# Second stage of a two-layer attention kernel: the order of the turns, projections and copies in every second slot

## The edit

On TensorE, `half_turn` moves behind `turn_p`, and `gates` behind `project_qk`. On ScalarE, the copies of the turned queries and keys (`qk_over`) go ahead of the copy of the turned tokens (`half_over`), and the copy of the projection (`raw_over`) ahead of the GELUs. The instructions themselves, their tiles and their waits stay as they are. Only the slots with a `first` half have another order.

```diff
@@ TensorE, one slot
                 if second is not None:
                     ups(second)
-                if first is not None:
-                    half_turn(first)
                 if s == 1:
                     first_turn(LAST_LANE)
                 if now is not None:
                     turn_p(now)
+                if first is not None:
+                    half_turn(first)
                 if s == 0:
                     heads_out(LAST_UNIT)
                 attention(3)
                 if second is not None:
                     down(second)
-                if first is not None:
-                    gates(first)
                 attention(4)
                 if third is not None:
                     project_qk(third, s)
+                if first is not None:
+                    gates(first)
@@ ScalarE, one slot
                 if now is not None:
                     exps(now)
+                if after is not None:
+                    qk_over(after)
                 if first is not None:
                     half_over(first)
-                if after is not None:
-                    qk_over(after)
                 attention(1)
...
                 attention(4)
+                if third is not None:
+                    raw_over(third)
                 if first is not None:
                     gelus(first, (0, 1))
-                if third is not None:
-                    raw_over(third)
                 attention(5)
```

## The computation

```python
x = x + attn(_layernorm(x))                # first stage: 16 heads of 8, causal, sequences of 512, rotary
x = x + ffn(_layernorm(x))                 # second stage, DEPTH = 2 layers:
def _layer(x, ...):
    h = shift_token(x)
    q, k, v = jnp.split(h @ wqkv, 3, axis=-1)       # 8 heads of 64
    q = l2norm(q) * qs
    k = l2norm(k) * ksc
    q, k = rotary_xpos(q, k)
    o = local_attention(q, k, v)                    # window of 64, softmax
    x = x + o @ wo
    h = shift_token(x)
    h = layernorm(h) * lg + lb
    a, g = jnp.split(h @ w1 + b1, 2, axis=-1)
    return x + (a * gelu(g)) @ w2 + b2
```

## The kernel as it stood

| | |
|---|---|
| median of 3 runs | 328.41 us |
| profiled execution | 328.54 us, span 326.8 us (slowest core) |
| TensorE matmul busy | 282.9 us, 87% |
| VectorE busy | 232.1 us, 71% |
| ScalarE busy | 223.7 us, 68% |
| GpSimd busy | 188.4 us, 58% |
| chain that ended last | PE 36%, ACT 24%, DVE 15%, issue 11% |

### Its profile

How to read it: one execution, slowest core, us unless ns; L and a number is a source line. 1 busy time by engine, 2 the same in 40 slices (tenths; PEclk the granted TensorE clock), 3 DMA queues, 4 the chain that set the end, 5 groups by cost and what they waited for, 6 DMA issues and landing times.

```text
span 326.8 us, 7168 instructions; the slowest of 8 cores (322.0 to 326.8 us)
## 1 busy us (share of the span) xinstructions
PE 282.9 (87%) x2495; PEld 175.6 (54%) x2495; DVE 232.1 (71%) x855; ACT 223.7 (68%) x447; POOL 188.4 (58%) x209
## 2 busy tenths in 40 slices
PE   8967898999869789988889989989899899898674
PEld 3424443343434234566556767757667666666563
DVE  6766898898877355897787676766857857866344
ACT  6333056767636777876789699698797897795711
POOL 6438124583322799859878669669667866910000
PEclk9997569999998999999999999999999999999989
DMA  6415356544302000111011011101101111112000
GB/s 137 142 66 156 95 152 175 170 118 118 120 3 98 4 0 1 35 35 38 6 39 33 7 40 34 36 7 37 36 4 40 35 24 36 34 37 48 10 24 16
DMA packets 15457, 18.32 MB, mean 56 GB/s; under 512 B 5284, under 2 KB 11057, under 8 KB 15421
## 3 DMA queue, kind: packets, MB, share of 16 engines
q1 hardware_dynamic: 15421, 17.86, 20.4%
HBM read 10.87 MB, written 2.10 MB: 40 GB/s over the span
## 4 chain that ended last, share of the span: by engine, by line
PE 36%; ACT 24%; DVE 15%; issue 11%; POOL 7%; SPq 3%; DMA 3%; ACTq 0%; POOLq 0%
ACT PX L1266 6%; PE ps L466 5%; PE ps L633 5%; PE ps L575 4%; DVE ps L921 4%; PE ps L750 3%; DVE PX L985 3%; PE ps L684 3%; PE ps L648 3%; DMA X<-in_x 2%; ACT L1162 2%; PE ps L526 2%; PE ps L668 2%; ACT L1306 2%; ACT G L1306 2%
## 5 line engine op out<-in xcount | busy, mean ns | idle before, releaser
L921 DVE CUSTOM_DVE_ANT_0 ps<-ps,causal 128x512 f32<-128x512 f32 (+3 forms) x128 | 59.4, 520 | 13.4 <-PE ps L529 8.9
L1486 POOL TENSOR_TENSOR inv<-ss,nhalf 128x16 f32<-128x16 f32 x16 | 46.9, 2929 | 1.3
L1502 POOL TENSOR_TENSOR RS<-RAW,rot 128x512 f32<-128x512 f32 x32 | 41.2, 1291 | 1.8 <-ACT RAW L1256 1.7
L1266 ACT ACTIVATE PX<-PX,nm 128x128 f32<-128x128 f32 x128 | 39.1, 390 | 0.0
L546 PE MATMUL ps<-QA,KA 128*128 128x512 bf16 (+3 forms) x128 | 33.8, 313 | 3.9 <-ACT PT L1220 2.1
L529 PE MATMUL ps<-KA,QA 96*128 96x512 bf16 (+1 forms) x112 | 31.3, 336 | 5.0 <-DVE nmax L921 4.5
L1220 ACT ACTIVATE opened<-ps 128x512 f32<-128x512 f32 (+1 forms) x48 | 23.3, 533 | 13.1 <-PE ps L546 12.8
L985 DVE CUSTOM_DVE_ANT_0 PX<-ps,band 128x128 f32<-128x128 f32 x128 | 28.2, 285 | 5.6 <-PE ps L668 5.5
L633 PE MATMUL ps<-wqkv,ZT 128*128 128x512 f32 x64 | 30.8, 603 | 0.9 <-ACT ZT L1231 0.9
L1220 ACT ACTIVATE PT<-ps 128x512 f32<-128x512 f32 (+1 forms) x48 | 23.1, 533 | 11.8 <-PE ps L546 11.3
L1256 ACT COPY RAW<-ps 128x1024 f32<-128x1024 f32 x16 | 16.2, 1012 | 16.9 <-PE ps L633 16.9
(11 more groups left out here) (152 smaller groups left out, 705.1 us busy)
## 6 DMA issues: line engine op xcount, KB each, us to landing
V_even<-V_odd SPq DMA_DIRECT2D x32, 130.0 KB, 2.4
QA<-parts SPq DMA_DIRECT2D x24, 96.0 KB
KA<-parts SPq DMA_DIRECT2D x24, 96.0 KB
wqkv<-in_wqkv SPq DMA_DIRECT2D x2, 768.0 KB, 4.2
parts<-opened SPq DMA_DIRECT2D x2, 384.0 KB, 2.6
parts<-opened SPq DMA_DIRECT2D x6, 128.0 KB
w<-in_w SPq DMA_DIRECT2D x1, 682.0 KB
X<-in_x SPq DMA_DIRECT2D x2, 256.0 KB, 5.9
```

What stands on the lines that cost most here:

```text
L921: ins = v.tensor_tensor_reduce(for_max(x)[:, c0:c0 + w], for_max(x)[:, c0:c0 + w], causal[:, S - w:S], -1.0, -NEG, ALU.add, ALU.min, nmax[ ...
L1266: ins = a.activation(PX[:, h * P:(h + 1) * P], PX[:, h * P:(h + 1) * P], ACT.Exp, bias=nm[:, h:h + 1], scale=-1.0)
L1486: g.tensor_tensor(inv[m % 2][:, :], ss[:, :], nhalf[:, :], ALU.pow).then_inc(inv_ready, 1)
L1502: ins = g.tensor_tensor(turned[:, w, :, :, :], by_half[:, w, :, :, :], table[:, w, :, :].unsqueeze(1).to_broadcast([P, H2, 2, E2 // 2]), A ...
```

## A guess before measuring

The prediction took ScalarE to set the pace in odd slots carrying a half. Its terms, 5 x 0.65 - 0.6 - 0.4 + 0.9 = 3.15 us, gave 331.6 us, range 328.8 to 334.0.

## On the chip

Run time went up by 0.69%.

The changed kernel takes 331.99 us (median) against 328.54 us; the ratio is 1.0069, 95% interval 1.004 to 1.0098: slower by about 2.3 us (0.0069 x 328.5), between 1.3 and 3.2 us. The ratio leaves out the runs in which the cores of one die ran long at a lower clock, while the medians count them; so the two medians stand further apart than the ratio says. The profiled execution took 331.28 us, the span of its slowest core is 329.6 us (326.8 before).

The account below looks back on a forecast made before the run.

Parts of the forecast that it names:

- the new order brings the turn of the exponentials nothing in a usual slot: TensorE, usual odd slots: its 0.88 us wait for tokens hides behind the exponentials, so their turn already starts on time.
- The cost per usual slot, 0.65 us: Slots 3 to 11: GELUs end last, so the third gate chunk and ScalarE's next work come 0.65 us later per slot.
- How I split it: ScalarE, usual odd slots: copy of the turned exponentials 0.35 us late, plus another 0.3 us waiting to copy the projection.
- Slots 3 and 13: Tokens come so late that ScalarE waits over 0.9 us; the new order gives back about 0.6 and 0.4 us.
- Slot 15: No query copies fill the gap, so ScalarE's copy of the turned exponentials starts 0.9 us later.
- The way to the other side, GpSimd's rotation as the hidden pace: Projection's copy 1.4 us earlier starts the rotation earlier; half passing through in five slots gives 325.0 us; faster by over 0.3%: 0.12.

## Afterwards

### Why the prediction was right, and where it was off

**Direction and size.** I forecast 331.6 us, up 3.15 us. The kernel came to 331.99 us, by the ratio up 2.3 us; the ratio is the fair measure of the change, and by it the forecast rise was some 0.9 us too large. The main cause stood in the forecast: in each odd slot ScalarE's table load and GELUs came to stand behind a longer row of TensorE work. After the exponentials TensorE turns them, turns the tokens and projects, and ScalarE copies the projection before it starts on the GELUs. ScalarE waits 0.45 and 0.25 us instead of 0.22 us, and its squares begin 8.62 us after the first exponential instead of 8.20. In slots 5 to 11 this is 0.41 to 0.49 us per pair of slots (the odd slot and the even one behind it), 1.73 us in all. With the tokens' turn put back ahead of the exponentials' everywhere, and the projection still ahead, the pair of slots 9 and 10 took 23.65 us against 23.72 changed and 23.31 before. So in these slots 0.34 of the 0.41 us comes from the early projection with the early copies of queries and keys; these copies alone, with nothing else changed, give 0.20. The moved turn adds 0.07 there.

**That the new order brings the turn of the exponentials nothing in a usual slot: right.** It starts 2.50 us after the first exponential in both kernels.

**The cost per usual slot, 0.65 us: mechanism right, size too large.** It measured 0.41 to 0.49. I added whole row durations (1.09 us for the turn of the exponentials, then the tokens' turn), but the next work on TensorE starts 0.93 and 0.22 us after the start of the one ahead (238.29, 239.22, 239.44 us in the changed kernel), since a row's duration contains the tail of the pipeline. Counted from the first exponential, the copy of the turned exponentials came 0.23 us late (240.10 - 235.79 against 238.78 - 234.70), not 0.35.

**How I split it: wrong in one point.** I charged half of it to ScalarE's late copy of the turned tokens, which makes the copy of the turned exponentials behind it late. With the tokens' turn put back in all slots that wait was gone, and the pair still took 23.65 us against 23.72: the copy of the projection waited 0.73 instead of 0.25 us. The two waits lie on one chain, and its end is the projection. I had also left out that the projection must wait for the key copy. With the projection alone moved ahead, this wait made the pair 1.14 us longer (24.45 us) and all pairs together 5.9 us longer; the kernel came out 2.45% slower, and its profile has clock falls in the middle of the stage besides.

**Slots 3 and 13: right that they fare better than the others, but not why.** I forecast a net +0.05 and -0.4 us; they took 0.33 and 0.49 us less. The copies of queries and keys placed first, with nothing else changed, give 0.35 and 0.56 us. In slot 3 the early projection takes this back, and the moved turn of the tokens restores it: with all turns put back slot 3 took 24.12 us, against 24.06 before and 23.73 changed. So the moved turn, which the forecast credited with 0.6 us in slot 3, is worth 0.39 us there with the projection ahead; with gates and projection in the old order it costs 0.48 (24.19 against 23.71). In slot 13 it costs 0.06 us (20.22 against 20.16), and the gain is the copies'.

**Slot 15: size.** This slot has no copies of queries and keys to fill the time. Forecast +0.9 us, measured +0.66 at full clock. With this one turn put back, the stretch to the end fell from 24.51 to 23.87 us. The ratio went from 1.0069 to 1.0039, a step that the intervals (1.004 to 1.0098, 1.0006 to 1.0072) do not separate.

**What the sum left out: the clock in the last slots.** At full clock the changes sum to +1.57 us. The other 0.7 us of the 2.3 is what the comparison shows beyond that sum. In the profiled runs the work from slot 15 to the end took 26.4 to 26.7 us on the four cores whose clock fell in it, against 24.51 at full clock; before, such cores took 24.5 to 24.6, and 25.1 where it fell later. The clock stood at its lower level for 6.8 us on each of the four, and for 3.4 us on each core that fell before the change. With the last slot's turn alone put back it was 3.4 us again, on the two cores that fell, with 24.5 and 24.7 us. So the moved turn in the last slot costs about 2 us on a core whose clock falls there, not 0.66. That this makes up all of the 0.7 us was not isolated. In the runs behind the ratios the slowest core's mean granted clock was 0.958 in the changed kernel, and 0.963 with the one turn or with all turns put back, which points the same way. The forecast's 3.15 us lies nearer the result than the changed slots alone would put it (+1.57 us), because too large terms stood in for this one; that part is luck.

**The way to the other side, GpSimd's rotation as the hidden pace: no.** The projection's copy came earlier as forecast, 5.57 us after the first exponential instead of 7.15 (241.85 - 234.70), and GpSimd's rotation with it, 6.66 us instead of 8.25. The pair of slots became 0.41 us longer all the same. These rows of GpSimd show it, first before (first exponential at 234.70), then after on a core with full clock (235.50):

```profile
242.95 2.37 POOL L1491 TENSOR_TENSOR RC<-RAW,rot 128x1024 f32<-128x1024 f32 x1 [3.18 <-ACT RAW L1256]
242.16 2.35 POOL L1491 TENSOR_TENSOR RC<-RAW,rot 128x1024 f32<-128x1024 f32 x1 [1.61 <-ACT RAW L1256]
```

The Trainium skill, ScalarE: Activation LUTs, What ACT_TABLE_LOAD costs, gives 1283 ns for a table load; the trace agrees with 1.28 us. It adds a drain of about 1380 ns to each switch; here the load began 0.02 us after the copy ahead of it had ended and the GELU 1.29 us after the load's start, so the measurement decides, and no such drain lies in these waits.

### What to carry to other kernels

Swapping two pieces of work on one engine pays only if the piece now in front could have started earlier; look for what released it before counting the wait ahead of the other. Then follow the moved piece to its reader: work put ahead of a table load, or behind a copy that frees its banks, hands its own wait to all that follows. When adding pipelined TensorE work, count from start to start, and put no extra TensorE work on the path in a slot where the clock may fall.

### What the hardware showed unexpectedly

The parts of a reordering do not add. In the pair of slots 9 and 10 the copies of queries and keys alone cost 0.20 us, the projection alone 1.14, the turns with ScalarE's copies 0.75; all together cost 0.41. So the early projection, dear by itself, gives 0.34 us back once turns and copies are moved.

A clock fall in the last slot can last twice as long when one turn of two matmuls moves: 6.8 us on all six fallen cores with the moved turn in slot 15, 3.4 us on all eight without it.

The place of a clock fall differs between cores that run the same program. With the turns and copies moved and the gates still ahead of the projection, the time from slot 3's first exponential to slot 5's took 24.19 us on seven cores and 25.81 us on core 1, where a window shows a granted clock of 0.71:

```profile
168.00:173.00 5.00, 5.00 (x40) 2.95 (x39) 1.78 (x5) 3.40 (x5) 0.76 (x1) 0.71 0.04 8
```

Such falls in the middle of the stage, which cost 1.4 to 1.7 us each, show in the profiles of this kernel and of the one with the projection alone, and once, in slot 13, with the last slot's turn put back; in the profiles before and after the change none do. At full clock these first two kernels lose only 3.3 and 5.9 us, summed over the odd slots; their ratios, 1.0167 and 1.0245, make it 5.5 and 8.0 us, though the intervals reach down to 3.1 and 5.8. The Trainium skill, TensorE: Matmul & The Clock Gate, What's actually happening, says that the monitor's counting does not restart with the kernel, so that the instant of a change varies. The differing places on the cores here (25.81 against 24.19 us for one stretch) fit this; no run isolates it.
